# Shuffled 1x1 jobs, other banks, narrower waits and a new tail order in a four-layer convolution kernel

### What is the reference?

```python
x = x + L0(_gn(x))   # see below
x = x + L1(_gn(x))   # conv3x3, gelu, conv3x3 at sampled points, 8x8 inverse transform,
                     # bilinear resize, times sigmoid(w3 * relu(w1 conv3x3)), then conv3x3 "after"
x = x + L2(_gn(x))   # conv3x3, bn, prelu, conv3x3, bn, + x + Haar edge
x = x + L3(_gn(x))   # two conv3x3 with weights summed over 10 experts, bn, relu

def L0(x):
    q = conv2d(conv2d(x, q_w, 0), q_dw, 1, groups=c)          # 1x1, then 3x3 depthwise
    kv = conv2d(conv2d(x, kv_w, 0), kv_dw, 3, groups=2 * c)   # 1x1, then 7x7 depthwise
    k, v = kv[:, :c], kv[:, c:]
    out = ifft2(fft2(patchify(q, 8)) * fft2(patchify(k, 8))).real
    out = unpatchify(out)
    out = layernorm_over_channels(out) * ln_w + ln_b
    return conv2d(out * v, proj_w, 0) + proj_b
```

### What was edited?

The window jobs are spread differently over the slots between the first eight patch convolutions (1, 2, 2, 2, 3, 3, 3, 4 jobs before; 2, 2, 3, 2, 2, 2, 3, 4 after, with the first two jobs of the lower half ahead of the fifth patch convolution). The last job writes bank 6 and not bank 4, and the patch convolutions of the lower half wait only for the jobs in their own banks. The second set of k tables uses the banks in another order, and the first two patch convolutions wait for 6 and 8 of the 8 table evictions, where the first waited for all. The odd copies of the lower half are issued each after the one before has landed. In the second layer the first w1 chunk is issued ahead of the wait for the row copies. One matmul of 256 columns is added in the first group norm. In the tail of the first layer `scale(1, 1)` goes between the two `add_projection`, and both gates on GpSimd go one `affine` earlier.

```diff
-JOB_BANK = [n % WINDOW_BANKS if p != PARTS[-1] else 4 + (n - FIRST_JOB[PARTS[-1]]) % WINDOW_BANKS for n, (p, _) in enumerate(JOBS)]
+LAST_BANKS = 4, 5, 6, 7, 6
+JOB_BANK = [n % WINDOW_BANKS if p != PARTS[-1] else LAST_BANKS[n - FIRST_JOB[PARTS[-1]]] for n, (p, _) in enumerate(JOBS)]
...
-BETWEEN = spread(FIRST_JOB[0, 1], END_JOB[0, 1], STEPS) + spread(FIRST_JOB[1, 0], END_JOB[1, 0], STEPS)
+ODD_Q = END_JOB[1, 0] - NQP // NWP
+BETWEEN = spread(FIRST_JOB[0, 1], END_JOB[0, 1], STEPS - 1) + spread(FIRST_JOB[1, 0], ODD_Q, STEPS) + [(ODD_Q, END_JOB[1, 0])]
...
 TABLE_BANKS = (5, 6, 7, 4)
+K_BANKS = TABLE_BANKS + (5, 4, 6, 7)
...
                     sp.wait_ge(win_ev, piece_jobs(part, i))
+                    done = 32 * NEW_PIECES[part[0]].index(i)
+                    if part[0] == 1 and done:
+                        sp.wait_ge(odd_land[part], done)
                     sp.dma_start(odd[0:NF], even[NF:P]).then_inc(odd_land[part], 16)
+                    if part[0] == 1:
+                        sp.wait_ge(odd_land[part], done + 16)
                     sp.dma_start(odd[NF:P, 0:C * NE - BLK], even[0:NF, BLK:]).then_inc(odd_land[part], 16)
...
                 nc.tensor.matmul(ps[:, GNB, 0:3 * BLK], k("same_c"), k("eps_part"), start=True, stop=False)
+                if l == 0:
+                    keep_warm(TABLE_BANKS[0], 1, cols=BANK // 2)
                 pe.wait_ge(gn_tuple, l + 1)
...
-                        pe.wait_ge(tk_ev, i + 1)
+                        pe.wait_ge(tk_ev, 1 + K_BANKS.index(K_BANKS[n]))
                     for c in range(BANK // P):
-                        last = nc.tensor.matmul(ps[0:MKV[h], TABLE_BANKS[i], P * c:P * (c + 1)], ktoep[h][:, BANK // P * i + c, :], basis,
+                        last = nc.tensor.matmul(ps[0:MKV[h], K_BANKS[n], P * c:P * (c + 1)], ktoep[h][:, BANK // P * i + c, :], basis,
...
                 if half == 1:
-                    pe.wait_ge(win_ev, N_JOBS)
+                    pe.wait_ge(win_ev, jobs_in_bank(b, N_JOBS))
+                if n < 2:
+                    pe.wait_ge(tk_ev, TK if n == 1 else TK - 2)
...
-                pe.wait_ge(win_ev, END_JOB[half, 0])
+                pe.wait_ge(win_ev, jobs_in_bank(b + 1, N_JOBS) if half == 1 else END_JOB[half, 0])
...
             pe.wait_ge(vtab_land, 32)
-            pe.wait_ge(tk_ev, TK)
             for n in range(2 * STEPS):
...
             for e in range(2):
-                wait_hid(0, 4 * e + 3)
                 if e == 1:
                     conv3x3(W1_ORDER[0], cw["w1"], nin).then_inc(w1_full, 1)
-
+                wait_hid(0, 4 * e + 3)
...
             product(3 * STEPS + 2)
-            scale(1, 1)
             product(3 * STEPS + 3)
             add_projection(2)
+            scale(1, 1)
             add_projection(3)
...
             affine(3 * STEPS)
+            gate(1, 0)
             affine(3 * STEPS + 1)
-            gate(1, 0)
+            gate(1, 1)
             affine(3 * STEPS + 2)
-            gate(1, 1)
             add_bias(0)
```

More of the change, by code:

```diff
@@ L530, in _, with keep_warm @@
         def _(pe):
-            def keep_warm(bank, n, rows=tk):
+            def keep_warm(bank, n, rows=tk, cols=BANK):
                 for _ in range(n):
-                    nc.tensor.matmul(ps[:, bank, :], rows[:, 0:P], rows[:, 0:BANK], start=True, stop=True)
+                    nc.tensor.matmul(ps[:, bank, 0:cols], rows[:, 0:P], rows[:, 0:cols], start=True, stop=True)
             def group_norm(l):
@@ L1287, in _ @@
                 dve.wait_ge(tk_full, n + 1)
-                nc.vector.tensor_copy(tkv[0:MKV[h], h, c0:c0 + BANK // NF, :].rearrange("p c m -> p (c m)"), ps[0:MKV[h], TABLE_BANKS[i], :]
+                nc.vector.tensor_copy(tkv[0:MKV[h], h, c0:c0 + BANK // NF, :].rearrange("p c m -> p (c m)"), ps[0:MKV[h], K_BANKS[n], :]
                                       ).then_inc(tk_ev, 1)
```

### Where does the old version spend its time?

How to read it: one execution, slowest core, us unless ns; L and a number is a source line. 1 busy time by engine, 2 the same in 40 slices (tenths; PEclk the granted TensorE clock), 3 DMA queues, 4 the chain that set the end, 5 groups by cost and what they waited for, 6 DMA issues and landing times.

```text
span 321.8 us, 9441 instructions; the slowest of 8 cores (317.7 to 321.8 us)
## 1 busy us (share of the span) xinstructions
PE 302.6 (94%) x4116; PEld 193.7 (60%) x4116; DVE 189.6 (59%) x363; ACT 140.6 (44%) x260; POOL 110.6 (34%) x148
## 2 busy tenths in 40 slices
PE   8799989899969997899979999999999999999996
PEld 3499989799669893568854433334433345433443
DVE  2550566233696667887113927976899599820355
ACT  1066158778557572467342043300775300675100
POOL 2091077474933347365000032000810474720000
PEclk9989999999999999999999999999999999999999
DMA  6999403743450008202520002720025300044323
GB/s 172 307 339 284 123 2 105 197 124 104 110 148 6 2 4 291 57 4 53 129 67 2 2 0 50 169 55 0 3 68 136 69 0 2 2 104 109 73 117 131
DMA packets 11208, 29.94 MB, mean 93 GB/s; under 512 B 1856, under 2 KB 3392, under 8 KB 10592
## 3 DMA queue, kind: packets, MB, share of 16 engines
q1 hardware_dynamic: 11120, 29.22, 33.4%
q0 software_dynamic: 48, 0.13, 0.1%
HBM read 12.92 MB, written 2.10 MB: 47 GB/s over the span
## 4 chain that ended last, share of the span: by engine, by line
PE 77%; DVE 5%; issue 5%; DMA 4%; POOL 3%; ACT 3%; SPq 1%; POOLq 0%; DVEq 0%
PE ps L720 39%; PE ps L635 8%; PE ps L735 6%; PE ps L595 5%; PE ps L606 4%; DMA xs<-x_bands 3%; PE ps L570 2%; PE ps L555 2%; DMA arena<-arena 1%; PE ps L659 1%; PE ps L651 1%; PE ps L852 1%; PE ps L891 1%; PE ps L646 1%; PE ps L709 1%
## 5 line engine op out<-in xcount | busy, mean ns | idle before, releaser
L720 PE MATMUL ps<-arena 128*32 128x512 f32 (+3 forms) x840 | 84.4, 557 | 2.5 <-DMA arena<-arena 2.4
L720 PEld LDWEIGHTS ps<-arena 128*32 128x32 f32 x840 | 33.1, 108 | 51.4 <-issue 48.5
L720 PE MATMUL ps<-arena,l3w 128*32 128x512 f32 (+3 forms) x432 | 41.6, 545 | 0.2 <-DVE arena L1181 0.2
L936 ACT ACTIVATE arena<-xs,small 128x512 f32<-128x512 f32 (+2 forms) x27 | 18.1, 755 | 45.7 <-DVE small L1171 45.7
L635 PE MATMUL ps<-arena,tk 128*64 128x64 f32 x512 | 33.1, 223 | 4.9 <-issue 2.7
L635 PEld LDWEIGHTS ps<-arena,tk 128*64 128x64 f32 x512 | 31.3, 138 | 6.6 <-issue 5.9
L965 ACT ACTIVATE arena<-ps 64x512 f32<-64x512 f32 (+1 forms) x40 | 23.5, 588 | 22.4 <-PE ps L635 22.0
L635 PE MATMUL ps<-arena,tv 128*64 128x64 f32 x512 | 33.2, 223 | 0.0
L720 PEld LDWEIGHTS ps<-arena,l3w 128*32 128x32 f32 x432 | 18.8, 108 | 23.5 <-issue 23.2
L635 PEld LDWEIGHTS ps<-arena,tv 128*64 128x64 f32 x512 | 31.3, 138 | 1.1 <-issue 1.1
L1205 DVE TENSOR_TENSOR arena<-ps,arena 64x256 f32<-64x256 f32 x32 | 13.5, 422 | 19.4 <-ACT arena L965 19.0
(11 more groups left out here) (147 smaller groups left out, 491.0 us busy)
## 6 DMA issues: line engine op xcount, KB each, us to landing
arena<-arena SPq DMA_DIRECT2D x48, 132.0 KB, 2.4
arena<-arena SPq DMA_DIRECT2D x10, 288.0 KB, 4.8
arena<-arena SPq DMA_DIRECT2D x10, 287.0 KB, 5.0
arena<-k_toeplitz SPq DMA_DIRECT2D x1, 2048.0 KB, 15.6
tv<-v_table SPq DMA_DIRECT2D x2, 1024.0 KB, 20.0
xs<-x_rows SPq DMA_DIRECT2D x8, 256.0 KB, 3.1
arena<-arena SPq DMA_DIRECT2D x16, 119.0 KB, 2.3
out<-xs SPq DMA_DIRECT2D x3, 512.0 KB, 2.8
```

Of the source, the lines that this page charges most:

```text
L720: last = nc.tensor.matmul(ps[C * r:C * (r + 1), n if bank is None else bank, W * q.start:W * q.stop], w[:, r, dx, :], buf[:, q0 + q.start: ...
L936: nc.scalar.activation(nin[0][:, q0:q1, LEFT:LEFT + W], xq[:, q0:q1, :], ACT.Identity, bias=nmr, scale=rstd).then_inc(nin_a, 1)
```

### How long did it take before?

| what | before |
|---|---|
| median of 3 runs | 322.9 us |
| the profiled execution | 323.81 us, slowest core (core 3) span 321.8 us |
| spans of the 8 cores | 317.7 to 321.8 us |
| TensorE (PE) busy | 302.6 us, 94% of the span |
| VectorE (DVE), ScalarE (ACT), GpSimd (POOL) busy | 189.6, 140.6, 110.6 us |
| granted TensorE clock of core 3 | 0.59, 0.50, 0.50, 0.70 in the four microseconds from 15 to 19, 1.00 around them |
| idle of TensorE ahead of that stretch (second matmul of the first group norm) | 1.82 us |
| odd copies, 287 to 288 KB each, over the span | 4.8 and 5.0 us from issue to landing (median) |
| odd copies of the lower half | issued at 77.70, 78.50, 79.12, 80.24, 89.18, 89.69, 90.31, 91.16 us |
| issue of the late weights, once all patch convolutions are past | 119.91 us |

### Faster or slower?

New time over old: 0.9706, so faster.

The changed kernel takes 314.33 us (median of 4, 314.08 to 314.57) against 323.83 us of the kernel before in the same measurement (4 runs, 322.48 to 325.35): a ratio of 0.9706, 95% interval 0.9674 to 0.9739. In two other measurements the kernel before took 322.86 and 322.57 us, so the gain is 8.2 to 9.5 us; 6.9 were forecast.

What follows compares the result with a forecast made beforehand. TensorE, busy 302.6 of 321.8 us, was taken to bound the kernel, so only idle time could go. Terms 0.8 + 1.9 + 1.9 + 2.0 = 6.6, plus 0.3, gave 322.9 - 6.9 = 316.0 us, range 313.5 to 319.0.

Steps and rivals of the forecast that it cites:

- the narrower wait ahead of the ninth patch convolution: Ahead of the ninth patch convolution: the shorter eviction wait falls, 0.3 us left for the last job; within the jobs' 1.9 us.
- the low clock with the code break: Slowest core: half a microsecond of low clock after the first statistics, or part of a 1.86 us issue gap; 0.3 us counted.
- K tables: Before the first patch convolution: the last table eviction holds it back 0.83 us; waiting for six of eight removes about 0.8.
- Job slots: Ahead of the fifth patch convolution: two jobs fill the longer of two eviction waits, together 2.2 us; 1.9 counted for both.
- The w1 chunk ahead of the wait for the row copies: At the longest row-copy wait, 1.9 us: a w1 chunk of some 2.8 us fills it, gaining 1.9 us.
- The tail: First layer's tail: gates one affine earlier and scale behind the first addition start centring about 2.0 us sooner.
- The way to end slower: Eight copies in series from about 76 us stall the fifteenth patch convolution by 6 us or more: 324 us; slower, chance 0.02.

### Why was the prediction right, and the step that was too small?

The forecast was 316.0 us (313.5 to 319.0) from 322.9; 314.33 was measured. The main cause of the gain is that idle times of TensorE, which was busy 94% of the span, were removed or shortened: the span of the slowest core fell by 9.5 us and TensorE's busy time only by 1.5. The largest is the first layer's tail, 2.3 us by the kernel with the old order put back (316.63 us); next the wait for the row copies, 1.9 us by the kernel with the w1 chunk put back behind it (316.27 us). The forecast came 1.7 us short: two of its terms were mis-sized, the narrower wait ahead of the ninth patch convolution (too much) and the low clock with the code break (too little).

- **K tables: waiting for six of eight evictions, 0.8 forecast.** The break between the last table and the first patch convolution was 0.83 us on every core and is gone; the stretch gained 0.7 in the traces. No run took this part alone.
- **Job slots, and the narrower wait ahead of the ninth patch convolution, 1.9 forecast.** The first was right in mechanism: two jobs now run where TensorE waited 1.4 us for ScalarE, and that stretch gained 1.7. With the old slots the wait was back on all eight cores, and the kernel took 315.41 and 314.90 us. The second was over-valued: the idle time fell from 0.8 to 0.4 us, since the last job now waits for the side job's eviction from bank 6, but the stretch gained only 0.1. The same matmuls of that stretch were busy 4.22 us before and 4.48 after, parted by that wait; what more there is to it is open. The sum of the two comes out at 1.8.
- **The w1 chunk ahead of the wait for the row copies, 1.9 forecast.** TensorE had waited 1.9 us with 2.6 us of ready work behind the wait. With the chunk put back the kernel took 316.27 us, 1.9 more.
- **The tail, 2.0 forecast.** The new order of work on VectorE and GpSimd shortened TensorE's wait for the addition from 2.6 to 0.4 or 1.0 us, and 1.6 us of the gain are that, by the cores that kept their clock. With the old order put back the kernel took 316.63 us. The scale of before took 1.67 us while a GpSimd addition and then a multiply ran; the scales of the last two banks, with GpSimd idle, took 0.69 us. The Trainium skill, SBUF — State Buffer, "Who interferes with whom", says that a VectorE instruction with two inputs in SBUF contends with a GpSimd instruction that reads SBUF; these rows agree. In the changed kernel the scale starts together with a GpSimd multiply, and on four cores the scale took 1.25 us and the multiply 0.69, on the other four the scale 0.69 and the multiply 1.2; TensorE waited 1.0 us on the first four and 0.4 on the others.
- **Low clock and code break, 0.3 forecast for both.** This is the step that failed, by size and by place: 0.3 us were counted, and some 1.2 to 1.9 us are measured (0.8 for the clock, 0.35 to 1.05 for the break). The forecast looked for the low clock after the first statistics, as in the one execution profiled, and gave the added matmul up to half a microsecond. Without that matmul nothing came back. The clock was mostly lost in the tail. With the old tail order put back, six of eight cores ran at half their clock behind the 2.6 us wait, one of them for 3.4 us; in the kernel before with one-by-one copies four cores did, between 120 and 126 us, and none at the first statistics. The one profile at hand for the forecast showed a loss at 15 us on two cores and none in the tail. In the kernel before 96 of 152 cores had a mean clock of 0.996 or less, in the changed one 1 of 32, and 24 of 32 with the old tail order put back. So one order of instructions gave back the wait and, on the slowest core, some 0.8 us of clock. For the tail 2.0 us were forecast and 2.3 measured, but only 1.6 of them are the wait that the forecast reckoned with; that the number came out is in part luck. The code break inside the tenth patch convolution was 0.3 to 1.9 us on seven of eight cores; with the one-by-one copies alone it went, and the kernel before took 321.52 us in place of 322.57. With the copies side by side in the changed kernel the break was smaller, 0.36 to 0.67 us on five cores, and the kernel took 314.68 us.
- **The way to end slower.** It supposed the eight copies of the odd windows in series, at 5 us each, to land near 116 us and stall the fifteenth patch convolution. The trace of SyncE's queue after says otherwise; the last three issues, start us, us, what:

```profile
90.08 0.46 SPq L484 DMA_DIRECT2D arena<-arena  x1
94.14 0.46 SPq L481 DMA_DIRECT2D arena<-arena  x1
97.98 0.46 SPq L484 DMA_DIRECT2D arena<-arena  x1
```

  A copy that runs alone lets the next one start 3.0 to 4.2 us after its own issue on this core, not 5, and the first is issued at 74.31. The last, issued at 97.98, lands near 102, over 7 us ahead of the fifteenth patch convolution at 109.55.

What stays open: by differences of medians the experiments taken one at a time do not add up to the whole (2.3 + 1.9 + 0.8 + 0.35, with 0.7 for the tables by the trace, is 6.1 us of 8.2 to 9.5). By ratios to the kernel before, measured beside each of them, the four cost 3.1, 2.5, 2.1 and 0.9 us, which with the 0.7 is 9.3 us; each is known to some 1.3 us to either side, and the changed kernel was not measured again beside them. The median of the kernel before moved by 1.3 us between measurements, which is enough for either sum. No run took the k tables or the narrower wait ahead of the ninth patch convolution alone.

### What carries over to other kernels?

A wait of the bottleneck engine can cost more than its length: if TensorE stands still for 2 to 3 us, look at the granted clock behind the gap, on every core and over several executions, since one profile can miss it. Where a wait stands ahead of work that does not need it, put that work first; here a chunk of 2.6 us filled a wait of 1.9 us on the bottleneck engine, and 1.9 us were gained. When a job is moved to another buffer to free one wait, look at who held the new buffer last.

### What did the hardware show that was not expected?

- **The clock is lost on some cores and not on others behind the same wait.** In one execution of the changed kernel with the old tail, all eight cores waited 2.6 us at the same place; six fell to half clock and two did not; in one of the kernel before with one-by-one copies four of eight did. In the profiled execution of the kernel before none of the seven cores that waited 2.6 us there fell, and two cores fell after a wait of 1.6 and 1.8 us at 15 us instead.
- **Copies between SBUF regions can stop TensorE, without any semaphore.** With up to four copies of 287 KB in flight in the kernel before, TensorE broke off in the middle of a run of matmuls, at the same instruction on seven of eight cores, for 0.3 to 1.9 us. In that stretch the queue for instructions moved one packet of 16 KB: on core 3 it began in the half microsecond from 93.0 and TensorE went on at 96.05, on core 7 from 90.0 and at 92.81. In the changed kernel with the copies side by side again it began on core 1 in the one from 91.5, as the last packets of the copies ended, and TensorE went on at 94.30. So in these three breaks TensorE went on 2.3 to 3.1 us after a packet had begun. A packet in the stretch is not enough for a break: on the slowest core of the changed kernel packets began from 87.5 and from 90.5, the second inside the tenth patch convolution (89.44 to 91.31), and there was none. The break went on all eight cores when the copies ran one at a time in the kernel before, and moved to another instruction where the list of work was another. One break of 0.29 us is left on one core of the changed kernel without its added matmul, where the copies run one at a time. The Trainium skill, Runtime: NRT & Kernel Launch, "Instruction fetch mechanics", says that the sequencer fetches its code in 16 KiB blocks over a DMA queue of its own; the packets of 16 KB agree. That a late block is what stopped TensorE is argued from these times; the two runs show that the copies bring the break, and no row names the block.
